# Two-head decay attention: the half without the diagonal first, and the diagonal block transposed in two 64-row tiles

## What was changed

In each slot the half of the shifted scores without the diagonal block comes first ("turn" 0) and the half with it second. The transpose of the diagonal block is made in two tiles of 64 rows. The first runs in the half of the array's rows that the slot's shifted scores use, straight behind them, and raises a new semaphore, `near_mm`. TensorE waits for that semaphore before it issues the second tile, which uses the other half of the rows. In an even slot the second tile stands behind the first `score` of the next slot, in an odd slot directly behind the first tile and ahead of `values`. Both tiles write the same PSUM bank.

```diff
+    def turn_of(t, half):
+        return half ^ 1 ^ (t // G)
...
-            def shifted(i, half):
+            def shifted(i, turn):
                 p, t, r = i // U, i % U // 2, i % 2
-                u = use_of(i, half)
+                u, half = use_of(i, turn), turn_of(t, turn)
...
-                if cut == after:
+                if turn == 0:
                     x.then_inc(x_mm, 1)
 
-            def diagonal(i):
+            def diagonal(i, z):
                 p, t, r = i // U, i % U // 2, i % 2
-                u = use_of(i, t // G)
+                u = use_of(i, 1)
+                at_z = slice(z, z + P // 2)
+                lo = t % G * P + z
                 pe.wait_ge(dg_ok, START + p * U + 2 * t + 2 - r)
-                nc.tensor.transpose(ps_x[u % NX][:, t % G * P:(t % G + 1) * P], DG[p % 3][:, r * TB + t, :],
-                                    ident[:, :]).then_inc(x_mm, 1)
+                return nc.tensor.transpose(ps_x[u % NX][:, lo:lo + P // 2], DG[p % 3][at_z, r * TB + t, :],
+                                           ident[at_z, at_z])
+
+            def rest_of_diagonal(i):
+                pe.wait_ge(near_mm, START + i + 1)
+                diagonal(i, (1 - i % 2) * 64).then_inc(x_mm, 1)
...
-                diag = i % U // 2 // G
-                for half in range(2):
-                    if ahead < N:
-                        score(ahead, half)
-                    shifted(i, half)
-                    if half == diag and diag == 0:
-                        diagonal(i)
-                if diag == 1:
-                    diagonal(i)
+                if ahead < N:
+                    score(ahead, 0)
+                if i % 2 == 1:
+                    rest_of_diagonal(i - 1)
+                shifted(i, 0)
+                if ahead < N:
+                    score(ahead, 1)
+                shifted(i, 1)
+                diagonal(i, i % 2 * 64).then_inc(near_mm, 1)
+                if i % 2 == 1:
+                    rest_of_diagonal(i)
                 if i % 2 == 1 and i >= 3:
                     values((i - 3) // U, (i - 3) % U // 2)
```

More of the change, by code:

```diff
@@ L1954, in heads_decay @@
     x_mm, e_ok, pv_mm, ov_ok = ph.sem("x_mm"), ph.sem("e_ok"), ph.sem("pv_mm"), ph.sem("ov_ok")
-    nr_ok, table_ok = ph.sem("nr_ok"), ph.sem("table_ok")
+    nr_ok, table_ok, near_mm = ph.sem("nr_ok"), ph.sem("table_ok"), ph.sem("near_mm")
     N = NP * U
@@ L1959, in heads_decay, with use_of @@
     with_m = lambda r: slice(r * 64, r * 64 + MROW)
-    def use_of(i, half):
+    def use_of(i, turn):
         turns = min((i + TURN) // U + 1, NP)
-        return 2 * i + half + turns
+        return 2 * i + turn + turns
+    def turn_of(t, half):
+        return half ^ 1 ^ (t // G)
     def turn_use(p):
@@ L2076, in exps @@
             def exps(i):
-                for half in range(2):
-                    u, n = use_of(i, half), 2 * i + half
+                for turn in range(2):
+                    u, n = use_of(i, turn), 2 * i + turn
                     act.wait_ge(x_mm, START + u + 1)
@@ L2126, in turned @@
                 nc.tensor.transpose(ps_x[u % NX][0:U, 0:P], mx[p % 3][:, :], ident[:, :]).then_inc(x_mm, 1)
-            def shifted(i, half):
+            def shifted(i, turn):
                 p, t, r = i // U, i % U // 2, i % 2
-                u = use_of(i, half)
-                if half == 0 and i % U == 0:
+                u, half = use_of(i, turn), turn_of(t, turn)
+                if turn == 0 and i % U == 0:
                     pe.wait_ge(minus_in[p % 2], LOADS * (p // 2 + 1))
@@ L2156, in values @@
                     for half in range(2):
-                        j, w = 2 * r + half, 4 * (p * TB + t) + 2 * r + half
-                        pe.wait_ge(e_ok, START + use_of(2 * (p * TB + t) + r, half) + 1)
+                        j, turn = 2 * r + half, turn_of(t, half)
+                        w = 4 * (p * TB + t) + 2 * r + turn
+                        pe.wait_ge(e_ok, START + use_of(2 * (p * TB + t) + r, turn) + 1)
                         if t == 0:
```

## The program it belongs to

```python
scores = jnp.einsum('bhqd,bhkd->bhqk', qh, k_rec) / math.sqrt(d)
decay = jnp.exp(-LAMBDA_DECAY * jnp.abs(t[:, None] - t[None, :]))
scores = scores * decay[None, None, :, :]
attn = jax.nn.softmax(scores, axis=-1)
out = jnp.einsum('bhqk,bhkd->bhqd', attn, v_rec)
```

## Baseline

| | before |
|---|---|
| median of 3 runs | 3158.12 us (3157.39 to 3162.52) |
| profiled execution, time / span | 3161.49 us / 3159.7 us |
| TensorE matmul (PE) busy | 2781.0 us, 88% |
| TensorE weight load (PEld) busy | 1690.0 us, 53% |
| VectorE (DVE) busy | 1915.8 us, 61% |
| ScalarE (ACT) busy | 1543.2 us, 49% |
| GpSimd (POOL) busy | 971.9 us, 31% |
| mean granted TensorE clock | 0.933 of 2.4 GHz |

### One profiled run, no edit

One profiled execution on the slowest core, in us unless ns is written; L12 is line 12 of the kernel. 1 busy time (PEld: TensorE's weight loads), 2 busy tenths in 40 slices (PEclk: granted clock), 3 DMA queues, 4 the chain that ended last, 5 costly groups with the idle time before them and its releaser, 6 DMA issues. The chain is left out here.

```text
span 3159.7 us, 47927 instructions
## 1 busy us (share of the span) xinstructions
PE 2781.0 (88%) x15714; PEld 1690.0 (53%) x15761; DVE 1915.8 (61%) x4248; ACT 1543.2 (49%) x2936; POOL 971.9 (31%) x1386
## 2 busy tenths in 40 slices
PE   8999999999998199998887099998769998997889
PEld 3444444444435088997454088997434554544543
DVE  7678878878826844443555844443876663527852
ACT  4257777777761045543212044543435665255644
POOL 4322222222211045543101045544354443120121
PEclk9989999999999599999898599999888999998989
DMA  8722222222214134433102144433454442200001
GB/s 293 234 62 64 71 78 64 71 77 64 73 32 145 43 106 86 89 80 60 40 0 87 49 111 84 90 80 60 114 136 113 106 107 70 66 1 0 0 7 47
DMA packets 185013, 249.78 MB, mean 79 GB/s; under 512 B 40904, under 2 KB 129736, under 8 KB 184800
## 3 DMA queue, kind: packets, MB, share of 16 engines
q1 hardware_dynamic: 153024, 212.12, 22.4%
q0 software_dynamic: 30720, 33.98, 6.7%
q10 hardware_dynamic: 1056, 1.02, 0.1%
HBM read 154.49 MB, written 90.92 MB: 78 GB/s over the span
## 5 line engine op out<-in xcount | busy, mean ns | idle before, releaser
L2058 DVE CUSTOM_DVE_ANT_0 s0Ah_SD<-s0Ah_ps_s,s0Ah_table 128x1024 f32<-128x1024 f32 x512 | 608.2, 1222 | 153.3 <-PE s0Ah_ps_s L2116 151.8
L2082 ACT ACTIVATE s0Ah_PM<-s0Ah_ps_x 128x512 f32<-128x512 f32 x1024 | 530.2, 602 | 190.6 <-PE s0Ah_ps_x L2141 99.9
L2116 PE MATMUL s0Ah_ps_s<-s0Ah_plus_k,s0Ah_plus_q 48*128 48x512 f32 x1024 | 410.8, 462 | 0.5 <-DVE s0Ah_mx L2058 0.5
L2038 POOL TENSOR_TENSOR s0Ah_DG<-s0Ah_SD,s0Ah_mx 128x128 f32<-128x128 f32 x512 | 204.5, 399 | 552.0 <-DVE s0Ah_mx L2058 552.0
L2116 PEld LDWEIGHTS s0Ah_ps_s<-s0Ah_plus_k,s0Ah_plus_q 48*128 48x128 f32 x1024 | 161.7, 186 | 240.8 <-DVE s0Ah_mx L2058 156.6
L2161 PE MATMUL s0Ah_ps_v<-s0Ah_PM,s0A_V 128*17 128x512 f32 x2048 | 273.7, 607 | 0.0
L2141 PE MATMUL s0Ah_ps_x<-s0Ah_plus_q,s0Ah_plus_k 50*128 50x512 f32 (+3 forms) x640 | 236.8, 387 | 0.0
L2141 PE MATMUL s0Ah_ps_x<-s0Ah_minus_q,s0Ah_minus_k 50*128 50x512 f32 (+3 forms) x640 | 219.8, 391 | 0.0
L2339 DVE CUSTOM_DVE_ANT_0 s4Ch_SD<-s4Ch_ps_s,s4Ch_table 128x264 f32<-128x264 f32 x448 | 168.4, 429 | 82.8 <-PE s4Ch_ps_s L2420 80.3
L2368 ACT ACTIVATE s4Ch_PM<-s4Ch_ps_x 128x512 f32<-128x512 f32 (+1 forms) x256 | 131.1, 564 | 114.2 <-PE s4Ch_ps_x L2447 114.1
L2150 PE MATMUL s0Ah_ps_x<-top_ident,s0Ah_DG 128*128 128x128 f32 x512 | 169.1, 330 | 0.0
(11 more groups left out here) (461 smaller groups left out, 6636.9 us busy)
## 6 DMA issues: line engine op xcount, KB each, us to landing
s1W_raw_w<-in_L_ffn_w SPq DMA_DIRECT2D x16, 1024.0 KB
s3W_raw_w<-in_L_ffn_w SPq DMA_DIRECT2D x16, 1024.0 KB
s0A_parts<-s0Ap_sp_top SPq DMA_DIRECT2D x24, 512.0 KB
s0A_parts<-s0Ap_sp_rest SPq DMA_DIRECT2D x24, 512.0 KB
s0Ah_plus_q<-s0A_parts SPq DMA_DIRECT2D x64, 128.0 KB, 2.6
s0Ah_plus_k<-s0A_parts SPq DMA_DIRECT2D x64, 128.0 KB, 3.0
s0Ah_minus_q<-s0A_parts SPq DMA_DIRECT2D x64, 112.0 KB, 2.6
s0Ah_minus_k<-s0A_parts SPq DMA_DIRECT2D x64, 112.0 KB, 2.8
```

The costliest lines, as they stand in the source:

```text
L2038: nc.gpsimd.tensor_tensor(DG[p % 3][:, r * TB + t, :], SD[i % NSD][:, t * P:(t + 1) * P], mx[p % 3][:, r * TB + t:r * TB + t + 1].to_broad ...
L2058: nc.vector.tensor_tensor_reduce(SD[i % NSD][:, :], ps_s[i % 2][:, :, :].rearrange("p a n -> p (a n)"), table[:, (TB - 1 - t) * P:(TB - 1 ...
L2082: nc.scalar.activation(PM[n % NPB][:, :], ps_x[u % NX][:, :], ACT.Exp).then_inc(e_ok, 1)
L2116: x = nc.tensor.matmul(ps_s[i % 2][:, half, :], q[at(r), t * P:(t + 1) * P], k[at(r), half * GT:(half + 1) * GT], start=True, stop=True)
```

## Forecast, written ahead of the run

TensorE's order of work was taken to bound the stage. Waits of 0.34 us less 0.28 us of gains made 0.06 us a pair, times 256 pairs 15 us more: 3172 us, range 3120 to 3215 us.

## Measured

New time over old: 1.005, so close to no change.

| | before | after |
|---|---|---|
| median | 3160.08 us (11 runs: 3157.39 to 3170.26, and one of 4064.58) | 3175.26 us (11 runs, 3167.02 to 3192.74) |
| profiled execution, span | 3159.7 us | 3177.8 us |
| PE / PEld busy | 2781.0 / 1690.0 us | 2781.7 / 1755.0 us |
| DVE / ACT busy | 1915.8 / 1543.2 us | 1915.7 / 1565.3 us |

The ratio of after to before is 1.005, with a 95% interval of 1.003 to 1.007: slower by 15 us.

The account below looks back on a forecast made before the run.

Parts of the forecast that it names:

- hidden weight loads: In each slot's diagonal transpose: 64-row tiles stream half as long and first-tile weights load under the matmul before, giving back up to 0.28 us a pair.
- the waits: TensorE's waits for the first tile before the second, odd and even slots together: 0.34 us a pair longer.
- The wait in the odd slot: Nothing lies between the two tiles: 0.50 us in place of 0.26, all of the difference charged, 0.24 us.
- The wait in the even slot: A score runs meanwhile on the other rows and gives part of the wait back: 0.10 us charged.
- The strongest case for a faster kernel: Split rows free another 0.15 us a pair, as full-height transposes hold up two loads: about 3135 us; faster by over 0.2%: 0.40.

## Review

### Why the prediction was right

**The outcome and its cause.** The time was forecast as 3172 us, about 15 us more, and measured as 3175.3 us against 3160.1 us, a ratio of 1.005 (1.003 to 1.007). The main cause is that TensorE waits in every odd slot for its own first tile before it may issue the second, which lies in the other half of the rows. With that wait and that change of rows taken away in odd slots alone (both tiles out of the same rows), the kernel took 3098.5 us, 64 us under the kernel before beside it, where the changed kernel was 15 us over: 79 us. The other two parts of the change are gains, which the wait more than eats up. The new order alone took 3130.1 us, 27 us less than before, and both parts without a wait took 3093.3 us, another 37 us less. So the terms are -27, -37 and +79 us.

**By pairs of slots.** A group of eight pairs took 23.63 us before, 22.93 us with the order alone, 21.77 us with the tiles and no wait, and 24.14 us with the whole change. A pair is thus changed by -0.09, -0.15 and +0.30 us, in sum +0.06 us. The prediction had -0.28 us for hidden weight loads and +0.34 us for the waits, in sum +0.06 us as well. Seen by slots, that its sum came out is luck. In the odd slot it had 0.24 of wait less 0.14 of load, +0.10 us, and the runs show +0.15. In the even slot it had 0.10 less 0.14, -0.04 us, and the runs show nothing. For the new order it had nothing, and the runs show -0.09. (A small slip besides: 15 us on the median of 3158 us give 3173, not 3172.)

**The wait in the odd slot: right.** The prediction added the first tile's end, a semaphore, a weight load that can't go ahead and the second tile, to 0.50 us in place of the whole transpose's 0.26 us. The trace shows 0.47 us (tile at 713.13, value products at 713.60). Without the wait the same two tiles take 0.20 us, so the wait itself is 0.27 us of it, nearly all of the 0.30 us a pair. The rest comes from one tile in eight, where the pair lost 0.51 us.

**The wait in the even slot: wrong.** The prediction charged 0.10 us a pair. It costs nothing: with the wait in odd slots alone the kernel still took 3172.9 us, and first tile to first tile stayed 0.96 us with the wait or without. Putting the second tile behind the next score doesn't explain it either, for directly behind the first tile it gave the same 3172.2 us. What sets this stretch is ScalarE's release of a PSUM bank. The odd slot's second half writes the same one of three banks as the even slot's first half, so it waits for ScalarE's exponential of that half. In the changed kernel this exponential starts at 712.19 us and takes 0.60 us, and the odd slot's second half loads its weights at 712.84, 1.19 us behind the start of the pair at 711.65. With whole transposes in the new order the same load comes at 706.10, 1.20 us behind the start at 704.90. In these two kernels and four others (no wait at all, the wait in even or in odd slots alone, the second tile directly behind the first in every slot), in all pairs of tiles 2, 5 and 6 read from 300 us on, this load stands 0.05 us behind the end of that exponential. So nothing that the even slot does sooner or later shows in the time, as long as it ends before the release. A fourth bank for these halves wasn't tried.

**The gain: its size nearly right, its reason half right.** The prediction gave back 0.28 us a pair, 0.14 us in each slot, through weight loads hidden under the matmul before. The runs show 0.24 us a pair, of which 0.15 us come with the tiles and 0.09 us with the order. The 0.15 us come from the odd slot: from the load behind the bank's release to the value products, it took 0.64 us with a whole transpose (706.10 to 706.74) and 0.49 us with two tiles and no wait (704.83 to 705.32). In the even slot the first tile does start sooner, 0.52 us behind the pair's start where the whole block started 0.67 us behind it, but the bank is released at the same time. The step that failed with it is the price of the order: the prediction had no term for it. Before, tiles 0 to 3 transposed the diagonal block between the two halves and took 3.03 us a pair. Tiles 4 to 7 transposed it at the end of the slot and took 2.82 us. The rows that the prediction rested on were of a pair of the slow sort, and it took them for all pairs. A look at one pair of each sort would have shown 0.2 us a pair in half of the pairs, and with it that the order alone would win.

**Why a transpose in the middle costs more.** It cuts the score and shifted matmuls of a pair in three runs, that is stretches without a full-height transpose, in place of two. These matmuls take 0.42 + 0.67 + 0.44 us in three runs and 0.67 + 0.66 us in two. Behind each full-height transpose a run begins with its weight loads at the same time as its matmuls, whereas within a run they are loaded ahead; that this is the whole reason is read from the timelines and wasn't tested apart. In the Trainium skill, the page TensorE: Matmul & The Clock Gate (section The mechanism) says that a weight load is pulled ahead of running matmuls where its row groups don't conflict with theirs, or where it goes to the background weight buffer. The traces show such loads: a 64-row tile's load began 0.16 us ahead of its tile (704.96 and 705.12 us with the wait in even slots alone), the whole block's within 0.01 us of its transpose. But free row groups weren't the condition here, for at 704.96 us a shifted matmul in the same half of the rows was running (start 704.86 us, 0.41 us long).

**Why the wait can't simply go.** Both tiles write one PSUM bank from different halves of the rows. The Trainium skill, page TensorEngine Tiling (Array Packing), section Restrictions and Gotchas, says that different row tiles can't access the same PSUM bank at the same time and that the program has to keep them apart. No run here shows it, since two tiles from different halves without a wait weren't tried; the experiments took the need for the wait away by using one half's rows for both. So the 0.27 us are the price of the wait and of the change of halves together.

**The strongest case for a faster kernel** was that splitting would free 0.15 us a pair more than the 0.28 us. All the freed time was 0.24 us, so it didn't come about, but the kernel without the odd wait shows how near it lay: 64 us under before.

**Delaying the odd tile too is no way out.** With it behind the next slot's score, the kernel took 3210 to 3243 us, 2% more than before. The bank's last piece then came behind the value products, ScalarE stood idle for it 1.02 us in the pair that was read, and TensorE waited in turn for ScalarE to free a bank.

### What to carry to other kernels

A wait of TensorE for its own last matmul stops not only the next matmul but also the weight loads behind it, so price it as the rest of the matmul, the load and the matmul (0.47 us here against 0.20 us without the wait), and look whether another wait already ends later at that place, for then it is free. When a change has two parts, price the order and the split apart: here the first alone would have won 27 us (22 us by the pairs), and the second with its wait lost 42. Where a loop runs in several variants (here the tile decides where the diagonal falls), read one turn of each before taking a row for all.

### What the runs showed of the hardware

- Two full-height transposes of a pair of slots cost about 0.2 us more between half-height matmuls than at the ends of the slots, beyond their own 0.26 us each: 3.02 against 2.82 us for the same tile with the same instructions in another order.
- Two transposes of 64 rows and 64 columns in one half of the array, back to back, took 0.20 us to the next instruction, less than one of 128 rows and 128 columns at 0.26 us, with twice as many weight loads (0.14 to 0.15 us each).
- Two tiles in different halves with a semaphore in between took 0.47 us: 0.27 us from the first tile's start to the second's weight load, 0.20 us from there to the value products.
- A weight load for a bank that ScalarE had to free came 0.05 us behind the end of ScalarE's 0.60 us exponential, in every such pair read.
